# Three heads' transpositions and one rounding at other places of a turn

**Profile.** How to read it: one execution, slowest core, us unless ns; L and a number is a source line. 1 busy time by engine, 2 the same in 40 slices (tenths; PEclk the granted TensorE clock), 3 DMA queues, 4 the chain that set the end, 5 groups by cost and what they waited for, 6 DMA issues and landing times.

```text
span 1745.0 us, 46028 instructions
## 1 busy us (share of the span) xinstructions
PE 1726.5 (99%) x13422; PEld 1636.3 (94%) x13422; DVE 1404.0 (80%) x4394; ACT 997.0 (57%) x2863; POOL 559.0 (32%) x881
## 2 busy tenths in 40 slices
PE   8999999999999999999999999999999999999997
PEld 8999999999999999999999999999999999999996
DVE  6888878878778888788787788887887877888877
ACT  4456655556655566555566555665555665556655
POOL 0133333333324333333333243333333332433322
PEclk9999999999999999999999999999999999999999
DMA  5222332223332223322233322233222333222320
GB/s 184 58 68 77 93 79 66 71 71 87 78 87 61 71 75 91 81 66 71 71 86 80 85 62 71 75 93 79 67 71 71 86 81 85 62 71 75 93 65 20
DMA packets 129708, 134.40 MB, mean 77 GB/s; under 512 B 21136, under 2 KB 117648, under 8 KB 129680
## 3 DMA queue, kind: packets, MB, share of 16 engines
q1 hardware_dynamic: 129680, 134.05, 28.7%
HBM read 48.24 MB, written 12.58 MB: 35 GB/s over the span
## 4 chain that ended last, share of the span: by engine, by line
PE 96%; DVE 1%; DMA 1%; ACT 1%; issue 0%; SPq 0%; POOL 0%; POOLq 0%; DVEq 0%; ACTq 0%
PE psum L419 24%; PE psum L421 24%; PE psum L420 24%; PE psum L453 10%; PE psum L590 5%; PE psum L470 5%; PE psum L558 1%; PE psum L543 1%; PE psum L479 1%; DMA scores_sb<-w_gnn 1%; PE psum L440 0%; PE psum L645 0%; SPq L383 0%; ACT scores_sb L948 0%; ACT probs_sb L948 0%
## 5 line engine op out<-in xcount | busy, mean ns | idle before, releaser
L923 ACT ACTIVATE probs_sb<-scores_sb,neg_max_sb 128x256 f32<-128x256 f32 x744 | 369.8, 500 | 110.1 <-DVE neg_max_sb L1358 110.1
L1358 DVE CUSTOM_DVE_ANT_0 scores_sb<-psum,amask_sb 128x256 f32<-128x256 f32 x744 | 282.4, 420 | 111.5 <-PE psum L590 93.4
L419 PE MATMUL psum<-act_hi_sb,w_hi_sb 128*128 128x256 f32 x1152 | 333.7, 290 | 0.4 <-DVE act_lo_sb L1267 0.4
L421 PE MATMUL psum<-act_hi_sb,w_lo_sb 128*128 128x256 f32 x1152 | 325.7, 283 | 0.0
L420 PE MATMUL psum<-act_lo_sb,w_hi_sb 128*128 128x256 f32 x1152 | 325.4, 282 | 0.0
L453 PE MATMUL psum<-ident_sb,probs_sb 128*128 128x128 f32 x1488 | 220.2, 275 | 1.7 <-ACT probs_sb L923 1.7
L419 PEld LDWEIGHTS psum<-act_hi_sb,w_hi_sb 128*128 128x128 f32 x1152 | 220.3, 191 | 0.8 <-issue 0.6
L420 PEld LDWEIGHTS psum<-act_lo_sb,w_hi_sb 128*128 128x128 f32 x1152 | 220.6, 191 | 0.0
L421 PEld LDWEIGHTS psum<-act_hi_sb,w_lo_sb 128*128 128x128 f32 x1152 | 220.1, 191 | 0.0
L912 ACT ACTIVATE qk_sb<-psum,bqk_col_sb 128x256 fp32r<-128x256 f32 x186 | 78.1, 471 | 201.3 <-PE psum L421 201.2
L453 PEld LDWEIGHTS psum<-ident_sb,probs_sb 128*128 128x128 f32 x1488 | 172.0, 141 | 20.5 <-ACT probs_sb L923 8.0
(11 more groups left out here) (174 smaller groups left out, 4449.6 us busy)
## 6 DMA issues: line engine op xcount, KB each, us to landing
qk_stack_sb<-qk_sb SPq DMA_DIRECT2D x1116, 64.0 KB, 2.0
xt_raw_sb<-xt SPq DMA_DIRECT2D x32, 384.0 KB, 3.4
x_rows_sb<-x SPq DMA_DIRECT2D x32, 384.0 KB, 3.1
out<-o_sb SPq DMA_DIRECT2D x31, 384.0 KB, 2.7
adj_rows_sb<-adj SPq DMA_DIRECT2D x32, 256.0 KB, 2.6
adjt_rows_sb<-adjt SPq DMA_DIRECT2D x32, 256.0 KB, 2.6
probs_t_sb<-w_gnn SPq DMA_DIRECT2D x2, 576.0 KB, 4.8
probs_t_sb<-w_qkv SPq DMA_DIRECT2D x2, 576.0 KB, 7.1
```

Of the source, the lines that this page charges most:

```text
L419: nc.tensor.matmul(dst, a_hi, b_hi, start=first, stop=False)
L421: return nc.tensor.matmul(dst, a_lo, b_hi, start=False, stop=last)
L923: last = nc.scalar.activation(probs[:, k % 3, i, :], scores[:, k % 3, i, :], ACT.Exp, bias=neg_max[:, k, i:i + 1], scale=-1.0, accum_out=p ...
L1358: last = nc.vector.tensor_tensor_reduce(out=scores[:, h % 3, i, :], in0=ring("qk", h)[:, i * S:(i + 1) * S], in1=amask[:, i, :], scale=-1. ...
```

**Timings so far.**

| what | value |
| --- | --- |
| device time, median of 3 runs | 1747.58 us (1747.29 to 1748.23) |
| the profiled execution's own time | 1746.72 us |
| its span | 1745.0 us |
| TensorE busy | 1726.5 us (99%) |
| VectorE busy | 1404.0 us (80%) |
| ScalarE busy | 997.0 us (57%) |
| granted TensorE clock | 0.998 |
| one turn, from one start of `project(0, 0)` to the next (793.79 to 847.09 us) | 53.30 us |
| start to start of 256-column projection matmuls | 0.12 us |
| the same after a return from transpositions (797.30 to 797.50 us) | 0.20 us |
| start to start of 384-column matmuls | 0.17 us |
| from the last such matmul to the first transposition of x1 (807.76 to 808.01 us) | 0.25 us |
| end of ScalarE's exponential of head 11 (796.65 us + 0.18 us) | 796.83 us |
| first `exponential(0, 0)`, `project(0, 4)`, first high part of x1 on ScalarE, first `query_key` matmul on TensorE | 806.35, 806.67, 808.57, 810.68 us |

**Computes.**

```python
# first block, for each of two layers
u = u_left * adj_tri + u_left * diag_mask + u_right * swapaxes(adj_tri, 1, 2)   # u_left, u_right: (h W h^T) / sqrt(384)
delta_exp_u = exp(u) * adj
attention = delta_exp_u / (sum(delta_exp_u, axis=2) + 1e-10)
h_lin = h @ W_lin[l].T + b_lin[l]
h = relu(layer_norm(attention @ h_lin, ln_a[l], ln_b[l]))
# second block
scores = q @ k^T / sqrt(32) + beta * adj
scores = where(adj > 0, scores, -9e15)
out = softmax(scores) @ v
```

**Change tried.** On TensorE the transposition of head 11 goes behind `project(0, 1)`, that of head 0 into `project(1, 1)` between its two sides, and that of head 4 behind `head_values(0)`. On ScalarE the copy of head 11 goes behind the second projection, and the high part of the second linear block (`project(0, 4)`) is taken before `exponential(0, 0)`. Work and data are the same.

```diff
@@ TensorE
-                def project(layer, f):
+                def project(layer, f, between=None):
...
                         for i, side in enumerate((RIGHT, LEFT)):
+                            if i == 1 and between is not None:
+                                transpose_head(between)
                             for k in range(DC):
...
                 project(0, 0)
                 if older:
-                    for h in range(HEADS - 3, HEADS):
-                        head_transpose(h, t - 1)
+                    head_transpose(9, t - 1)
+                    head_transpose(10, t - 1)
                 project(0, 1)
+                if older:
+                    head_transpose(11, t - 1)
                 project(0, 2)
...
                 project(1, 0)
-                transpose_head(0)
-                project(1, 1)
+                project(1, 1, between=0)
                 head_scores(3)
...
                 head_scores(6)
-                transpose_head(4)
                 if gat:
                     head_values(0, t)
+                transpose_head(4)
                 head_scores(7)
@@ ScalarE
                 if older:
-                    for h in range(HEADS - 3, HEADS):
-                        copy_transposed(h, t - 1)
+                    copy_transposed(9, t - 1)
+                    copy_transposed(10, t - 1)
+                    if not gnn:
+                        copy_transposed(11, t - 1)
...
                 project(0, 0)
                 project(0, 1)
+                if older:
+                    copy_transposed(11, t - 1)
                 project(0, 2)
                 project(0, 3)
+                project(0, 4)
                 exponential(0, 0)
-                project(0, 4)
                 split_exponential(0)
```

**Predicted.** The prediction took TensorE, busy for 99% of the span, to bound the kernel. Its terms, 5.0 + 3 + 2 = 10 us, led from 1747.58 to 1737.5 us, with a range of 1729 to 1746.

**Effect.** The edit saved 1.1% of the run time.

The changed kernel takes 1729.1 us (median of 4 runs, 1726.2 to 1730.47), the kernel before 1747.43 us in the same comparison (median of 4, 1746.64 to 1748.23). The ratio is 0.9893 with a 95% interval of 0.9876 to 0.991: 18.3 us, or 1.1%, faster. The forecast was 10 us.

The account below looks back on a forecast made before the run.

Parts of the forecast that it names:

- TensorE bounds the kernel, and the pace is read from its starts: Whole kernel: TensorE is busy 99% of the span; its queue's pace in a turn of about 53 us counts, shown by starts.
- a wait of 0.16 us, 5.0 us in all: Head 0's transposition on TensorE: waits 0.16 us for its exponential, gone after the move; 5.0 us over 31 turns.
- 0.1 us a turn, 3 us: Head 4's four transpositions before head_values: 0.22 us too long, part perhaps paid elsewhere; counted 0.1 us a turn, 3 us.
- 0.19 us net, of which VectorE will eat most, so 2 us: Heads 9 to 11 on TensorE: 0.27 us wait, net 0.19 us, 5.7 us over 30 turns; VectorE limits it to 2 us.
- the second return to projections: Heads 9 to 11 on TensorE: going back to projections a second time costs 0.08 us, taken off the 0.27 us wait.
- ScalarE's new order: I count nothing: ScalarE: first exponential about 0.7 us later, x1's high parts perhaps 0.3 us; query_key starts over a microsecond later, so nothing.
- The sum: Whole kernel: heads 0, 4 and 9 to 11 added as 5.0 + 3 + 2 = 10 us, from 1747.58 to 1737.5 us.

**Why the direction was right and the size was too small.**

The kernel is 18.3 us faster, where 10 us were forecast. **The main cause is that three stalls of TensorE of about the same size are gone from each turn**, and the turn fell from 53.30 to 52.62 us. By the starts on TensorE, 0.21 us went at head 0, 0.19 us around head 4, and 0.25 us in the stretch of heads 9 to 11 and x1, where head 11's move and ScalarE's order work as a pair. The forecast had 0.16, 0.10 and some 0.07 us a turn for the three. Most is missing at the third, because ScalarE's order was counted as nothing.

- **"TensorE bounds the kernel, and the pace is read from its starts": right.** TensorE is busy for 99% of the span before and after; of the 0.68 us a turn, 0.65 us are found in five stretches of its starts.
- **Head 0, "a wait of 0.16 us, 5.0 us in all": right in kind, too small.** With this move alone the kernel took 1739.67 us, 7.9 us less than the 1747.53 us of before. The forecast took the gap in front of the transpositions and left out that the four themselves were slow behind it: they lasted 0.41 us there and last 0.36 us now. The place gives 0.21 us, and the turn 0.26 us with this move alone.
- **Head 4, "0.1 us a turn, 3 us": too small, because a wait in front of the group was left out.** With this move alone the kernel took 1739.69 us, 7.8 us less. The stretch from the scores of head 6 to the end of those of head 7 fell from 2.26 to 2.07 us with the whole change. The forecast read only the length of the four transpositions (0.58 instead of 0.36 us), and feared that the values, put behind the scores, would pay part of those 0.22 us again. They did: the values now start 0.09 us late (0.33 instead of 0.24 us), and the transpositions behind the values last 0.42 us, 0.06 us too long. What stays of the 0.22 us is some 0.07 us. About 0.10 us more was a wait for head 4's exponential: before, the transposition started 0.34 us after the start of the scores in front of it, where 0.24 us is the undisturbed step.
- **Heads 9 to 11, "0.19 us net, of which VectorE will eat most, so 2 us": right about VectorE, for this move alone.** With head 11 alone moved the kernel took 1747.5 us against 1747.18 us, and the 0.11 us came back in front of the transposition of x1 (1.75 instead of 1.64 us). The net size was 0.12, not 0.19 us. The forecast took 0.09 us for each of twelve transpositions, but 0.11 us lie between the starts of two, and only the last of a group is followed by a projection after 0.03 us. So twelve in a row last 1.47 us undisturbed (0.60 + 8 x 0.109), the wait was 0.12 of the 1.59 us, and the second return to projections (0.08 us) is paid for by the second short last step.
- **"ScalarE's new order: I count nothing": wrong, and this is the step that failed in kind.** The forecast followed the delay of the first exponential forward, to the high parts of x1 and query_key, and found slack there. It did not ask what the delay moves on GpSimd. Before, GpSimd's masking product ran beside the second of VectorE's two normalisations of x1, and the pair took 1.40 us; with the order changed it takes 0.87 us. That pair stands at the end of the chain for which TensorE waits. The order alone brings 4.6 us (1742.59 against 1747.18 us). With it taken out of the full change the kernel takes 1734.56 us; with it taken out and GpSimd made to wait until x1 is normalised, 1727.56 us. The turns say the same (52.62, 52.87 and 52.62 us for the full change, without the order, and with GpSimd held). So the collision of GpSimd with VectorE is the whole of its effect on the turn.
- **The sum failed by treating two moves as separate.** Head 11's move brings TensorE to x1 0.12 us earlier, ScalarE's order makes x1 ready 0.53 us earlier. Alone, the first gives 0.02 us a turn and the second 0.13 us (53.28 and 53.17 us). With the others in place the order gives 0.25 us, the 0.13 us of old wait and the 0.12 us of head 11. The forecast saw that VectorE would take the gain back, and did not see that the same change lifted that limit.

The transposition of x1 itself fell from 0.80 to 0.75 us, and this belongs to the same wait. In every trace where x1 came late, 0.16 us lie between the first and the second of its six transpositions, and 0.11 us where it was ready; the other four steps take 0.11 us in all of them. Heads 0, 4 and 11 show the same 0.05 us where they had to wait, and so does head 4's group behind the values, which did not. Why a group starts so, no run here shows.

**What to carry to other kernels.**

Where one engine is busy for 99% of the span, look at the starts of its instructions: a gap in front of a step can be a wait, and so can the same step lasting longer in one place than in others. Before you count a reordering on a slack engine as free or as worthless, follow what it triggers, also on engines that only share a resource with the critical one. And look for pairs: a move that brings the bounding engine earlier to a meeting and a move that brings the other side earlier are worth more together than singly.

**What was not expected of the hardware.**

- VectorE's normalisation (128x384, float32, from and to SBUF, with two per-partition scalars) takes 471 to 482 ns alone and up to 1009 ns beside a GpSimd product of two SBUF tensors. Before, it ended at 807.88, 0.21 us after GpSimd's recorded end of 807.67. There GpSimd kept its pace, 741 ns, where it took 734 ns after the change. In the first two turns of the kernel before it looks the other way round: GpSimd's product started 0.12 and 0.22 us after the start of the second normalisation, VectorE's pair took its 0.87 us, and the product took 0.96 and 0.85 us. The first of them:

```profile
62.01 0.87 DVE L1320 TENSOR_SCALAR x_sb<-c_sb,mv_sb,root_sb 128x384 f32<-128x384 f32 x2
62.52 0.96 POOL L1731 TENSOR_TENSOR u_sb<-u_sb,adjt_rows_sb 128x256 f32<-128x256 f32 x1 [0.54 <-ACT u_sb L876]
```

  The Trainium skill's page "SBUF — State Buffer", section "Who interferes with whom", says that VectorE and GpSimd share a pair of ports, that a tensor_scalar on VectorE can take it in a two-port mode, and that the later of the two is blocked. The trace agrees in that one engine loses and the other does not, with 0.53 us lost of a product of 0.74 us. By the recorded starts, though, it was VectorE that lost while its instruction had started 0.05 us before GpSimd's (806.88 and 806.93), with its own first normalisation still running until 806.96. Which of the two came first to the ports, and that the instruction was in that mode, no run here shows.
- Going from 128x128 transpositions to the values, which fill 32 columns of the array each, TensorE needed 0.20 us from the last transposition's start to the first value's, where 0.03 us lead to a projection: 0.17 us more. Going to the values from the scores cost 0.09 us. The other 0.05 us of the 0.22 us around head 4 is the slow start of a group that has waited (0.16 instead of 0.11 us from its first transposition to the second). The order of short steps of different shapes is worth as much as a wait.
